# Transposes of the probabilities moved to the head of TensorE's round

### Which function is being tuned?

```python
q = jnp.einsum('bmd,de->bme', x, Wq)        # x: 2048 x 64 x 128, weights 128 x 128
k = jnp.einsum('bmd,de->bme', x, Wk)
v = jnp.einsum('bmd,de->bme', x, Wv)
r = jnp.einsum('bmd,de->bme', x, Wr)
scores = jnp.einsum('bme,bne->bmn', q, k)
alphas = jax.nn.softmax(scores, axis=2)
new_e = jnp.einsum('bmn,bne->bme', alphas, v)
return jax.nn.relu(r + new_e)
```

### Which lines change?

The four transposes of pair n-1 (with their two semaphore waits, and the signal to VectorE that copies the result) are issued as the first thing of a round, ahead of t of half 0, instead of between the product of half 0 and t of half 1. In TensorE's stream they then stand directly behind the scores and the attend of the round before. Nothing else is changed.

```diff
@@ -290,14 +290,14 @@
                     if attended:
                         await_attend(*at(n, k, r, -1))
 
+                if attended:
+                    transpose_p(n - 1, (r - 1) % R)
                 if scored:
                     project_t(n + 1, (r + 1) % R, 0)
                 if exists(n) and past(n, 1):
                     product(n, r, 0)
                 elif not past(n, 0):
                     product(0, 0, 0)
-                if attended:
-                    transpose_p(n - 1, (r - 1) % R)
                 if scored:
                     project_t(n + 1, (r + 1) % R, 1)
                 if exists(n):
```

### What did one profiled run look like?

How to read it: one execution, slowest core, us unless ns; L and a number is a source line. 1 busy time by engine, 2 the same in 40 slices (tenths; PEclk the granted TensorE clock), 3 DMA queues, 4 the chain that set the end, 5 groups by cost and what they waited for, 6 DMA issues and landing times.

```text
span 923.9 us, 35614 instructions
## 1 busy us (share of the span) xinstructions
PE 906.3 (98%) x12568; PEld 816.6 (88%) x12568; DVE 672.6 (73%) x1155; ACT 724.5 (78%) x1413; POOL 474.8 (51%) x518
## 2 busy tenths in 40 slices
PE   8799999999999999999999999999999999999996
PEld 7799989998998998999899898899989989899995
DVE  4477777777767777777777777777777777777764
ACT  5578878887887887788788788778878878887885
POOL 4355554554555555455455545545555554554551
PEclk9899999999999999999999999999999999999998
DMA  9798988988998898888889889889889988988835
GB/s 146 142 194 186 197 182 194 186 181 190 191 186 182 194 185 181 193 187 183 188 192 185 183 194 186 181 192 189 184 185 193 185 182 193 187 181 191 185 105 149
DMA packets 703128, 168.42 MB, mean 182 GB/s; under 512 B 538752, under 2 KB 703104, under 8 KB 703104
## 3 DMA queue, kind: packets, MB, share of 16 engines
q1 hardware_dynamic: 701616, 167.76, 86.5%
q10 hardware_dynamic: 1488, 0.33, 0.2%
HBM read 67.37 MB, written 67.11 MB: 146 GB/s over the span
## 4 chain that ended last, share of the span: by engine, by line
PE 96%; SPq 3%; DMA 1%; ACT 0%; issue 0%; DVE 0%
PE s_ps L252 15%; PE att_ps L269 14%; PE prod L234 13%; PE prod L239 13%; PE prod L235 13%; PE t_ps L221 9%; PE t_ps L223 6%; PE t_ps L222 6%; PE pt_ps L280 6%; SPq L154 2%; DMA v_swapped<-ev 1%; SPq L160 0%; SPq L171 0%; ACT y_out L356 0%; DVE y_pre L434 0%
## 5 line engine op out<-in xcount | busy, mean ns | idle before, releaser
L475 POOL TENSOR_TENSOR xt_lo<-xt,xt_hi 128x512 fp32r<-128x512 f32 x255 | 327.7, 1285 | 364.8 <-ACT xt_hi L331 364.8
L239 PE MATMUL prod<-w_hi,xt_lo 128*128 128x256 f32 x1024 | 288.8, 282 | 4.7 <-DMA v_swapped<-ev 4.7
L337 ACT COPY t_sb<-t_ps 128x512 f32<-128x512 f32 x256 | 150.4, 587 | 178.9 <-PE t_ps L223 178.9
L234 PE MATMUL prod<-w_hi,xt_hi 128*128 128x256 f32 x1024 | 289.4, 283 | 0.0
L235 PE MATMUL prod<-w_lo,xt_hi 128*128 128x256 f32 x1024 | 288.5, 282 | 0.0
L343 ACT COPY ev<-prod 128x512 f32<-128x512 f32 x512 | 275.7, 594 | 6.0 <-PE prod L239 5.5
L405 DVE TENSOR_REDUCE row_max<-s_ps 128x8 f32<-128x512 f32 x128 | 88.5, 692 | 217.5 <-PE s_ps L252 217.5
L234 PEld LDWEIGHTS prod<-w_hi,xt_hi 128*128 128x128 f32 x1024 | 193.8, 189 | 23.0 <-ACT ev L343 0.4
L235 PEld LDWEIGHTS prod<-w_lo,xt_hi 128*128 128x128 f32 x1024 | 194.0, 189 | 6.3
L239 PEld LDWEIGHTS prod<-w_hi,xt_lo 128*128 128x128 f32 x1024 | 194.5, 190 | 4.9 <-issue 4.9
L482 POOL TENSOR_TENSOR p_norm<-probs,row_inv 128x256 f32<-128x256 f32 x256 | 151.5, 612 | 73.2 <-DVE row_inv L422 73.2
(11 more groups left out here) (33 smaller groups left out, 871.7 us busy)
## 6 DMA issues: line engine op xcount, KB each, us to landing
out_dram<-y_out SPq DMA_DIRECT2D x128, 512.0 KB, 3.4
x_in<-in_r_x_dram SPq DMA_DIRECT2D x508, 128.0 KB, 3.0
v_swapped<-ev SPq DMA_DIRECT2D x256, 128.0 KB, 2.4
x_in<-in_r_x_dram SPq DMA_DIRECT2D x6, 64.0 KB, 2.9
x_in<-in_r_x_dram ACTq DMA_DIRECT2D x2, 64.0 KB, 2.3
w_in<-in_L_rec_Wk_dram ACTq DMA_DIRECT2D x1, 64.0 KB, 2.1
w_in<-in_L_rec_Wq_dram SPq DMA_DIRECT2D x1, 64.0 KB, 2.3
w_in<-in_L_rec_Wr_dram ACTq DMA_DIRECT2D x1, 64.0 KB, 2.8
```

Source lines behind the costliest of these rows:

```text
L234: pe.matmul(prod[:, h, e], xh, w_hi[:], start=True, stop=False)
L239: last = pe.matmul(prod[:, h, e], xl, w_hi[:], start=False, stop=True)
L475: pool.tensor_tensor(xt_lo[:, r, c], xt[:, r, c], xt_hi[:, r, c], ALU.subtract).then_inc(xt_lo_ready, 1)
```

### What were the times without the change?

| | before |
|---|---|
| median of 3 runs | 921.99 us (921.53 to 922.38) |
| the profiled execution's own time | 925.75 us |
| its span in the trace | 923.9 us |
| mean granted TensorE clock | 0.993 of full speed |
| TensorE busy (PE) | 906.3 us, 98% |
| ScalarE busy (ACT) | 724.5 us, 78% |
| VectorE busy (DVE) | 672.6 us, 73% |
| GpSimd busy (POOL) | 474.8 us, 51% |
| ScalarE's copy of half a product (L343), mean | 594 ns |

### What was expected?

TensorE was taken to bound the kernel, busy 98% of the span. Keeping 0.04 to 0.11 us and adding 0.24 to 0.34 made each round 0.13 to 0.30 us longer, times 128 17 to 38 us: 947 us, range 934 to 961.

### What happened to the run time?

Run time went up by 4.8%.

The changed kernel took 966.08 us (median of 5 runs, 963.93 to 967.09) against 921.99 us (921.05 to 922.38) of the kernel before: a ratio of 1.0476, with a 95% interval of 1.0462 to 1.049. It is slower by 44.1 us, or 0.34 us in each of the 128 rounds. The forecast was 947 us, with a range of 934 to 961.

A forecast was written before the change was run, and what follows sets the result against it.

The forecast's parts named there:

- the 0.44 us: Between first products and second t: TensorE's gain when the transposes leave, 0.67 us there against 0.23 us in a run.
- the price of the head: Last attend to second t matmul: 0.67 us block plus about 0.11 replaces 0.54; 0.24 us more, up to 0.34.
- A second term: At the second product: TensorE waits for ScalarE's first copy, so only 0.04 to 0.11 of 0.44 us is kept.
- TensorE's own gain: Whole round, by TensorE alone, without the lost cover of ScalarE's work: 0.1 to 0.2 us shorter.

### Why was the prediction right in direction and too small in size?

**The main cause.** The move put four transposes ahead of the first t of a round and took them away from behind it, where they had covered ScalarE's work. ScalarE starts on a round when the first t is done, works its list in order, and the second product needs the fourth item of that list. In the changed kernel TensorE waits there in every round, 0.30 us, and loses another 0.1 us at the first matmul behind the wait, whose weight load starts with it and not ahead of it. That 0.4 us is the loss: with ScalarE's exponentials moved into its idle time the same order of TensorE's work took 916.25 us rather than 966.08. And with the transposes simply left out of the middle, and nothing put elsewhere, the kernel still took 917.44 us against 922.29: the wait ate 0.40 of the 0.44 us.

**The direction and the mechanism held.** The forecast said that the transposes were cover, that ScalarE's first copy of the product would be what the second product waits for, and that so little of the 0.44 us would be kept that the added work at the head wins. The trace of the changed kernel shows this wait, in each round, at this place (102 times between 100 and 850 us). The forecast also read that TensorE had no entry in the list of waits before. That holds for its matmuls; its weight loads stood there with 0.17 us in each round, behind the attends, and this bears on the next step.

**The step that failed is the price of the head.** The forecast put 0.24 us there, up to 0.34 if entering the transposes costs something. It is 0.39: 0.93 us from the last attend to the second t matmul, against 0.54 before. A second set of transposes at the head, with the middle kept, cost 0.40 us a round (973.5 us against 922.29). The forecast took the 0.67 us that the block needs behind the product, set it behind the attends, and at its lower end let it enter 0.11 us after the last attend, like an attend in a run. The entry takes 0.21 us. This is no cost of the transposes: before, the first t matmul entered 0.20 us after the last attend too, so the 0.54 us that the forecast took off held the late entry, and the block had to be given it again. That alone makes 0.67 + 0.20 - 0.54 = 0.33 us, so by the trace before the lower end was wrong and the upper end the likely value. The rest, 0.05 us, is the block itself, which takes 0.72 us behind the attends: its first weight load starts with the matmul there (405.70 and 405.71) and a tenth ahead of it behind the product (406.33 and 406.43). No term of the forecast had this. By itself the price of the head moves the time by 0.05 to 0.15 us a round, or 6 to 19 us.

**A second term came out at the edge of its range, by two misses that nearly cancel.** The forecast let TensorE restart 0.07 to 0.14 us after ScalarE's copy ended; in the trace the matmul starts 0.03 us after it (409.30, 409.33). But it left out that the first matmul after a wait holds TensorE for 0.23 us and not 0.12, which makes 0.14 together. So that this term fits is in part luck. What was kept of the 0.44 us is about 0.04 us, as the kernel with the middle left empty shows (4.9 us / 128), at the low edge of the 0.04 to 0.11 forecast. Both terms at their measured size give 0.39 - 0.04 = 0.35 us a round and 967 us; the forecast's 0.13 to 0.30 gave the range that the time missed by 5 us.

**TensorE's own gain was overrated too.** The forecast had 0.1 to 0.2 us a round by TensorE alone. In the changed kernel's trace it is 0.44 - 0.39 = 0.05 us. With the exponentials moved and the wait so removed, it was 0.04 us a round faster than the kernel before ((921.35 - 916.25) / 128), and 0.02 us faster than the kernel before with the same edit of ScalarE ((918.97 - 916.25) / 128). So even a kernel without the wait gains well under 1% from this move.

The Trainium skill, "Perfetto Trace Analysis", section Optimization Strategy, says to find the gaps of the engine that one is optimizing for, see which semaphore it waits on there, and make that dependency start sooner or end faster. The trace agrees: the gap was 0.58 us of idle weight loads a round, and moving ScalarE's exponentials out of the chain gave 50 us back, of which the kernel before gains 2.4 by the same edit.

What stays open: why work enters 0.1 us late behind the attends. The two semaphore waits of the transposes don't explain it by themselves: the same two stand ahead of them behind the product, where they enter after 0.12 us. Attends run as 64x64 tiles of the array, transposes and t as a full one; and in the kernel after, the step from the product (128x128) to the scores (128x64) is also 0.21 us and not 0.12 (403.38 to 403.59), with the waits issued a matmul earlier. Both speak for the change of tile. The Trainium skill, "TensorEngine Tiling (Array Packing)", section Key Properties, says that changing the tiling mode drains TensorE; that would fit. No run isolates it: none changes the tile alone, with the same kind of work and no waits between.

### What carries over to other kernels?

Work of the busiest engine that stands between another engine's start signal and the point that needs its answer is cover. Before moving it, measure that other engine's chain from signal to answer and compare it with what is left between them; also look for the next wait on the same chain, since shortening it for one consumer can leave the following one waiting. Price a block in its new neighbourhood: what enters it and what leaves it differ from place to place, and a wait can cost more than its gap (here 0.30 us, and 0.1 us at the matmul behind it).

### What did the runs show of the hardware?

- The same four transposes added 0.44 us behind a 128x128 product and 0.39 to 0.40 us behind 64x64 attends, where the way from the last attend to the second t matmul had taken 0.54 us without any transposes: moving them next to work of their own type saved only 0.05 us.
- Behind the attends the next work entered after 0.20 us (a t matmul, before) or 0.21 us (the transposes, after), where attends follow one another by 0.11; the first weight load there started 0.17 us late in each round of both kernels.
- A matmul that restarts TensorE after a wait holds it for 0.22 to 0.23 us where its like in a run hold 0.12. Its weight load starts in the same hundredth of a microsecond as the matmul in the kernel after, instead of a tenth ahead of it.
- On the changed kernel with ScalarE's rounding moved behind its copies of the product, the last matmul ahead of the scores started 0.16 us late in half of the rounds and in step in the other half, in a steady pattern of two and two; the loop body holds four rounds. The cause of the pattern wasn't looked into.
